# A vision transformer layer on eight cores: a new order for every engine's work

### What does this kernel compute?

```python
h = tok(x, W, b, class_token, pos_embed)          # 16x16 patches -> 196 tokens + class token, 192 wide
h = h + attn(layernorm(h), w_q, w_k, w_v, w_o, rel_emb)
h = h + ffn(layernorm(h), qkv_w, qkv_b, q_norm, k_norm, wg_w, wg0_w, wg1_w, proj_w, proj_b)

def attn(x):                                      # 8 heads of 96
    logits = einsum('bhqd,bhkd->bhqk', q, k) * 96 ** -0.5 + pos_bias
    return einsum('bhsd,hde->bse', softmax(logits) @ v, w_o)

def ffn(x):                                       # 12 heads of 64, a gate for each token and head
    q, k, v = split(x @ qkv_w + qkv_b)
    o = softmax((layernorm(q) * 64 ** -0.5) @ layernorm(k).T) @ v
    gates = 2 shared by softmax, 10 routed by softmax and the top 2, both weighed by softmax(x @ wg0_w) * 2
    return (gates * o) @ proj_w + proj_b
```

### Which lines change?

Only numbers in the order tables change, nearly all of them: the places of the heads, of the fills, of each engine's other items, the lags of each head and image (score, maximum, exponential, reciprocal, scale, turn, copy, mix), and the places of loads and stores. No function, tile, buffer or wait rule differs, and the same instructions are issued in another order. The number of an image is the key, LAST is image 7, and the tables without a key hold for image 0 (and wherever an image has no own entry). The places of image 7's gated heads are spread wider: 67.7 to 103.8 behind the image's start, where they were 42.1 to 59.7.

```diff
--- before.py
+++ after.py
-A_AT = [-0.89, 0.409, 1.563, 2.318, 3.488, 4.696, 5.379, 6.608]
-F_AT = [28.17, 28.171, 30.179, 30.18, 32.026, 32.027, 34.287, 34.288, 35.791, 35.792, 38.222, 38.223]
+A_AT = [-3.041, -0.771, 0.273, 1.83, 2.687, 4.799, 4.831, 6.098]
+F_AT = [28.334, 28.335, 29.49, 29.491, 31.634, 31.635, 33.901, 33.902, 36.091, 36.092, 37.789, 37.79]
...
 F_AT_OF = {
...
     6: {
-        "f": [28.058, 28.059, 30.338, 30.339, 31.857, 31.858, 34.656, 34.657, 36.311, 36.312, 39.76, 39.761],
+        "f": [29.209, 29.21, 31.432, 31.433, 33.89, 33.891, 37.632, 37.633, 40.239, 40.24, 44.007, 44.008],
     },
     LAST: {
-        "f": [42.126, 42.127, 45.396, 45.397, 48.238, 48.239, 53.138, 53.139, 57.134, 57.135, 59.715, 59.716],
+        "f": [67.715, 67.716, 74.215, 74.216, 79.51, 79.511, 87.398, 87.399, 98.225, 98.226, 103.829, 103.83],
     },
...
 FILLS_AT = {
-    "tok": [-154.499, -140.186],
-    "x1t": [-55.15],
-    "v1": [-43.266, -42.567, -40.973, -40.909],
-    "qk1": [-7.825, -3.553, -1.527, 0.027, 1.101, 4.603],
-    "out": [12.538, 13.614],
-    "x2t": [15.698],
-    "qk2": [17.036, 18.717, 18.718, 19.777, 21.188, 22.142],
-    "v2": [23.711, 24.959, 31.073, 31.569],
-    "ft": [27.651, 29.277, 29.659, 32.295, 33.405, 35.379],
-    "proj": [45.445, 46.1],
+    "tok": [-179.346, -147.076],
+    "x1t": [-91.579],
+    "v1": [-64.832, -55.452, -51.426, -47.062],
+    "qk1": [-24.783, -19.408, -14.224, -7.88, -1.387, 1.377],
+    "out": [13.794, 13.818],
+    "x2t": [16.428],
+    "qk2": [17.03, 17.567, 18.037, 19.262, 19.767, 21.914],
+    "v2": [20.821, 22.914, 29.478, 31.128],
+    "ft": [27.808, 27.934, 29.183, 30.275, 34.574, 37.178],
+    "proj": [44.603, 45.621],
 }
...
 FILLS_AT_OF = {
...
     3: {
-        "tok": [-11.074, -11.059],
-        "x1t": [-7.845],
-        "v1": [-4.746, -3.201, -2.561, -1.725],
-        "qk1": [-1.008, 0.47, 0.999, 3.818, 5.18, 5.927],
-        "out": [13.984, 15.83],
-        "x2t": [17.381],
-        "qk2": [19.015, 19.772, 20.13, 20.486, 21.287, 22.169],
-        "v2": [23.108, 24.221, 28.185, 31.178],
-        "ft": [26.659, 29.867, 30.336, 32.314, 35.7, 36.633],
-        "proj": [45.134, 46.315],
+        "tok": [-13.018, -11.519],
+        "x1t": [-6.981],
+        "v1": [-5.099, -2.073, -1.939, -1.024],
+        "qk1": [-0.691, 0.032, 1.205, 2.94, 5.102, 6.362],
+        "out": [14.174, 16.378],
+        "x2t": [18.557],
+        "qk2": [19.641, 20.019, 20.156, 21.963, 22.279, 22.975],
+        "v2": [23.767, 23.803, 28.03, 31.44],
+        "ft": [27.354, 27.613, 29.189, 32.159, 34.745, 35.693],
+        "proj": [45.093, 46.419],
     },
...
     6: {
-        "tok": [-11.175, -10.468],
-        "x1t": [-7.39],
-        "v1": [-4.851, -3.353, -2.508, -1.536],
-        "qk1": [-4.187, -0.345, 1.316, 2.79, 3.411, 5.784],
-        "out": [13.119, 14.443],
-        "x2t": [16.898],
-        "qk2": [18.306, 18.706, 18.883, 19.978, 20.191, 20.752],
-        "v2": [20.657, 22.482, 27.321, 29.634],
-        "ft": [28.537, 28.912, 29.896, 31.536, 34.254, 36.37],
-        "proj": [58.167, 58.832],
+        "tok": [-11.91, -11.024],
+        "x1t": [-7.196],
+        "v1": [-3.839, -3.06, -2.945, -2.334],
+        "qk1": [-3.53, -0.686, 0.688, 2.28, 2.937, 5.236],
+        "out": [13.485, 13.677],
+        "x2t": [16.697],
+        "qk2": [17.745, 18.181, 19.014, 20.028, 20.534, 21.536],
+        "v2": [20.746, 23.918, 29.272, 32.69],
+        "ft": [27.909, 31.023, 31.645, 34.26, 38.056, 39.99],
+        "proj": [68.894, 75.909],
     },
     LAST: {
-        "tok": [-12.4, -10.917],
-        "x1t": [-6.366],
-        "v1": [-4.698, -3.599, -3.166, -1.491],
-        "qk1": [-2.49, -0.2, 1.488, 1.602, 3.998, 4.141],
-        "out": [12.614, 13.252],
-        "x2t": [16.534],
-        "qk2": [21.013, 21.023, 21.544, 23.333, 24.803, 25.552],
-        "v2": [31.74, 32.529, 35.896, 43.112],
-        "ft": [40.546, 41.267, 44.241, 47.822, 50.716, 52.098],
-        "proj": [79.599, 81.885],
+        "tok": [-14.731, -10.975],
+        "x1t": [-5.476],
+        "v1": [-4.705, -3.596, -3.436, -1.977],
+        "qk1": [-2.541, -0.65, 0.283, 2.698, 3.218, 5.831],
+        "out": [15.76, 16.019],
+        "x2t": [20.259],
+        "qk2": [22.78, 23.201, 25.041, 25.275, 27.357, 36.64],
+        "v2": [30.546, 38.106, 57.599, 74.885],
+        "ft": [61.427, 64.233, 68.771, 79.442, 85.483, 89.918],
+        "proj": [164.071, 184.92],
     },
...
 HEADS_ON_PE = {
-    "a": {"turn_p": 2.362, "mix": 4.334, "score": 0.173},
-    "f": {"turn_p": 3.99, "mix": 3.998, "score": 0.684},
+    "a": {"turn_p": 3.684, "mix": 4.602, "score": -0.022},
+    "f": {"turn_p": 2.665, "mix": 4.502, "score": 0.409},
 }
 HEADS_ON_PE_OF = {
...
     ('a', 3): {
-        "turn_p": [2.74, 3.064, 2.931, 1.914, 3.504, 3.294, 3.444, 3.213],
-        "mix": [4.931, 4.328, 4.72, 4.682, 4.572, 4.581, 4.631, 5.186],
-        "score": [0.39, 0.355, 0.419, -0.59, 0.369, 0.505, 0.372, 0.484],
+        "turn_p": [2.499, 3.276, 2.753, 2.165, 3.471, 2.95, 2.483, 3.605],
+        "mix": [3.803, 4.553, 4.07, 4.728, 5.17, 5.326, 4.963, 5.368],
+        "score": [-0.211, 0.015, -0.089, -0.483, 0.842, 0.704, 1.313, 0.616],
     },
...
     ('f', 3): {
-        "turn_p": [3.06, 3.417, 3.54, 3.814, 2.852, 2.946, 3.524, 3.538, 3.533, 3.706, 3.453, 3.453],
-        "mix": [5.173, 3.998, 5.313, 3.998, 4.932, 3.998, 4.746, 3.998, 5.317, 3.998, 5.215, 3.998],
-        "score": [0.669, 0.684, 0.717, 0.684, 0.491, 0.684, 0.326, 0.684, 0.676, 0.684, 0.812, 0.684],
+        "turn_p": [3.614, 4.789, 3.255, 3.793, 2.856, 4.002, 3.56, 3.959, 2.266, 3.81, 3.64, 3.719],
+        "mix": [5.617, 4.502, 4.693, 4.502, 5.208, 4.502, 5.564, 4.502, 4.681, 4.502, 5.783, 4.502],
+        "score": [0.582, 0.409, 1.015, 0.409, 1.3, 0.409, 0.623, 0.409, 0.009, 0.409, 0.289, 0.409],
     },
...
     ('f', 6): {
-        "turn_p": [3.624, 3.79, 3.778, 5.014, 4.068, 4.638, 2.826, 3.764, 2.826, 3.002, 2.557, 3.631],
-        "mix": [7.178, 3.998, 5.955, 3.998, 5.592, 3.998, 4.638, 3.998, 6.423, 3.998, 6.291, 3.998],
-        "score": [1.254, 0.684, 0.969, 0.684, 0.55, 0.684, 1.356, 0.684, 0.267, 0.684, -0.004, 0.684],
+        "turn_p": [4.586, 5.514, 4.865, 5.294, 5.333, 6.169, 3.962, 6.582, 4.501, 5.62, 2.835, 3.54],
+        "mix": [9.304, 4.502, 8.306, 4.502, 8.561, 4.502, 7.704, 4.502, 10.675, 4.502, 11.395, 4.502],
+        "score": [1.295, 0.409, 0.746, 0.409, 1.105, 0.409, 0.562, 0.409, 0.478, 0.409, -0.533, 0.409],
     },
     ('f', 7): {
-        "turn_p": [4.02, 4.513, 3.241, 4.664, 4.741, 6.996, 5.352, 5.663, 5.684, 5.793, 5.05, 7.256],
-        "mix": [7.984, 3.998, 8.189, 3.998, 7.443, 3.998, 8.927, 3.998, 10.664, 3.998, 9.118, 3.998],
-        "score": [-0.497, 0.684, 0.589, 0.684, 0.173, 0.684, 0.181, 0.684, -0.168, 0.684, 1.014, 0.684],
+        "turn_p": [7.264, 10.057, 7.817, 10.474, 6.257, 9.247, 8.422, 9.828, 12.477, 12.907, 9.603, 10.361],
+        "mix": [15.289, 4.502, 13.501, 4.502, 13.892, 4.502, 21.308, 4.502, 19.227, 4.502, 18.166, 4.502],
+        "score": [-3.284, 0.409, -3.007, 0.409, 2.153, 0.409, -1.915, 0.409, -4.385, 0.409, 2.875, 0.409],
     },
...
 DVE_AT_OF = {
...
     LAST: {
-        "new_h": [-12.644, -11.111],
-        "normalise1": [-7.727],
-        "split_lo1": [-7.2],
-        "v_copy": [-5.142, -2.835],
-        "attended": [12.91, 13.969],
-        "normalise2": [16.219],
-        "split_lo2": [19.452],
-        "qk_bias": [21.548, 22.057, 22.483, 24.324, 27.273, 27.734],
-        "v_bias": [32.294, 33.304, 36.608, 43.242],
-        "variance": [23.564, 26.364, 31.547, 36.041],
-        "normalise_qk": [37.553, 39.83],
-        "gate_logits": [41.916],
-        "gates_select": [42.371],
-        "gates_scale": [42.879],
-        "output": [70.261, 74.115],
+        "new_h": [-14.152, -10.891],
+        "normalise1": [-7.94],
+        "split_lo1": [-5.668],
+        "v_copy": [-4.852, -3.967],
+        "attended": [15.105, 17.117],
+        "normalise2": [19.393],
+        "split_lo2": [21.471],
+        "qk_bias": [22.676, 26.344, 28.616, 30.16, 36.453, 50.653],
+        "v_bias": [44.48, 55.744, 67.3, 78.328],
+        "variance": [32.71, 44.257, 45.025, 59.012],
+        "normalise_qk": [60.245, 66.697],
+        "gate_logits": [58.703],
+        "gates_select": [67.798],
+        "gates_scale": [70.954],
+        "output": [121.323, 237.771],
     },
...
 SP_AT = {
-    "load_x": [-23.367],
-    "store": [76.511],
+    "load_x": [2.503],
+    "store": [164.54],
 }
 SP_AT_OF = {
     1: {
-        "load_x": [16.962],
-        "store": [69.989],
+        "load_x": [54.253],
+        "store": [153.358],
     },
...
 SP_ONCE = {
-    "write_distances": [-149.353],
-    "load_w2": [-38.9, -25.499],
-    "read_distances": [-35.167],
-    "load_bqk": [14.953],
-    "load_wo": [-17.932],
-    "load_biases": [8.755],
-    "load_wp": [-9.538],
+    "write_distances": [-139.854],
+    "load_w2": [-81.647, -57.624],
```

(322 more changed lines are left out.)

554 lines of the change are left out of this document (204 added, 350 removed).

### Where does the old version spend its time?

The page is one execution under the profiler, slowest core; times in us unless marked ns, Lnnn a source line. Parts: engine busy times, 40 slices in busy tenths (PEclk is TensorE's granted clock), DMA queues, the critical chain, the costliest instruction groups (busy, mean ns, idle before and its releaser), DMA issues.

```text
span 617.1 us, 12277 instructions; the slowest of 8 cores (610.8 to 617.1 us)
## 1 busy us (share of the span) xinstructions
PE 570.9 (93%) x3894; PEld 485.4 (79%) x3894; DVE 383.7 (62%) x1289; ACT 415.3 (67%) x1248; POOL 257.7 (42%) x240
## 2 busy tenths in 40 slices
PE   5876789989999999999999899999999999999797
PEld 5776777878798878987898778887899778867566
DVE  1636567765676567655687557665686667658721
ACT  2337736787669777686778657787778756964652
POOL 3005535533473337232553327432553345446231
PEclk9886899999999999999999899999999999999757
DMA  7799230030003100120004000040000000000000
GB/s 149 140 122 224 73 77 2 2 77 1 2 2 71 19 1 2 39 50 2 0 2 88 2 2 1 1 89 1 2 1 12 1 1 2 11 2 0 11 1 11
DMA packets 26721, 19.95 MB, mean 32 GB/s; under 512 B 10694, under 2 KB 26075, under 8 KB 26465
## 3 DMA queue, kind: packets, MB, share of 16 engines
q1 hardware_dynamic: 26657, 19.17, 15.6%
HBM read 17.75 MB, written 1.41 MB: 31 GB/s over the span
## 4 chain that ended last, share of the span: by engine, by line
PE 68%; ACT 10%; DVE 6%; SPq 5%; POOL 4%; issue 4%; DMA 3%; ACTq 0%; DVEq 0%
PE bank_q L1388 16%; PE bank_t L1527 9%; PE bank_c L1553 7%; PE bank_q L1459 6%; PE bank_s L1516 6%; PE bank_q L1477 5%; PE bank_s L1505 5%; PE bank_c L1542 4%; PE bank_q L1395 4%; ACT prob L1655 4%; PE bank_q L1366 4%; POOL ss L2102 2%; PE bank_q L1468 2%; ACT late L1642 2%; DMA dist<-dist_ext 2%
## 5 line engine op out<-in xcount | busy, mean ns | idle before, releaser
L2108 POOL TENSOR_TENSOR prob<-prob,rec 99x394 f32<-99x394 f32 x160 | 144.0, 902 | 228.7 <-DVE rec L2003 141.6
L1664 ACT ACTIVATE probt<-bank_t 99x396 f32<-99x396 f32 x160 | 76.9, 501 | 39.5 <-PE bank_t L1527 34.5
L1655 ACT ACTIVATE prob<-bank_s,negmax 99x197 f32<-99x197 f32 x192 | 79.3, 426 | 24.7 <-DVE negmax L1989 21.7
L2102 POOL TENSOR_TENSOR ss<-ss,eps_pow 99x12 f32<-99x12 f32 x32 | 75.2, 2352 | 48.3 <-DVE ss L1900 48.2
L1527 PEld LDWEIGHTS bank_t<-ident,prob 99*99 99x99 f32 x640 | 75.4, 175 | 22.2 <-POOL prob L2108 12.3
L1527 PE MATMUL bank_t<-ident,prob 99*99 99x99 f32 x640 | 86.3, 266 | 6.6 <-POOL prob L2108 6.4
L1989 DVE TENSOR_REDUCE negmax<-bank_s 99x2 f32<-99x394 f32 x96 | 51.3, 564 | 41.0 <-PE bank_s L1516 39.1
L1655 ACT ACTIVATE prob<-prob,negmax 99x197 f32<-99x197 f32 x128 | 57.4, 452 | 12.4 <-DVE negmax L1985 11.5
L1542 PE MATMUL bank_c<-probt,values 99*96 99x198 f32 (+1 forms) x256 | 54.0, 335 | 2.3 <-ACT probt L1664 1.8
L1979 DVE CUSTOM_DVE_ANT_0 prob<-bank_s,dist 99x197 f32<-99x197 f32 x128 | 41.4, 361 | 21.0 <-PE bank_s L1505 10.7
L1388 PE MATMUL bank_q<-w_lo_a,xh 128*99 128x384 f32 (+2 forms) x112 | 47.5, 424 | 5.8 <-DVE xh L1850 2.9
(11 more groups left out here) (143 smaller groups left out, 1299.7 us busy)
## 6 DMA issues: line engine op xcount, KB each, us to landing
ximg<-in_x SPq DMA_DIRECT2D x24, 196.0 KB, 4.1
ximg<-in_x SPq DMA_DIRECT2D x24, 189.0 KB, 5.0
qk<-in_L_ffn_qkv_w SPq DMA_DIRECT2D x1, 1152.0 KB, 12.2
dist<-dist_ext SPq DMA_DIRECT2D x7, 148.0 KB, 7.3
bqk<-in_L_ffn_qkv_b SPq DMA_DIRECT2D x1, 594.0 KB
out<-h1b SPq DMA_DIRECT2D x8, 74.2 KB
out<-h1b SPq DMA_DIRECT2D x8, 73.5 KB
dist<-in_L_tok_W SPq DMA_DIRECT2D x2, 288.0 KB, 4.0
```

The costliest lines, as they stand in the source:

```text
L1655: ins = nc.scalar.activation(prob[n % 4][:, r, 0:SEQ], a, ACT.Exp, bias=negmax[n % 4][:, r:r + 1], accum_out=psumr[n % 4][:, r:r + 1])
L1664: nc.scalar.activation(probt[n % PROBTS][:, :, :].rearrange("p a n -> p (a n)"), bank_t[n % BANKS_T][0:ROWS, 0:2 * COLS], ACT.Copy).then_i ...
L2102: nc.gpsimd.tensor_tensor(b, a, eps_pow[0:ROWS, 0:n], ALU.pow).then_inc(done, 1)
L2108: nc.gpsimd.tensor_tensor(pr, pr, rec[n % 4][:, :].unsqueeze(2).to_broadcast([ROWS, TILES, SEQ]), ALU.mult).then_inc(s_prob, 1)
```

### How fast was the old version?

| | before |
|---|---|
| median of three runs | 617.24 us |
| the profiled execution's own time | 618.88 us |
| span of the slowest core (1), of the fastest (7) | 617.1 us, 610.8 us |
| mean granted TensorE clock, core 1 | 0.953 |
| TensorE matmul busy | 570.9 us (93%), 3894 |
| VectorE busy | 383.7 us (62%), 1289 |
| ScalarE busy | 415.3 us (67%), 1248 |
| GpSimd busy | 257.7 us (42%), 240 |
| TensorE's share of the chain that ended last | 68% |
| mean DMA rate | 32 GB/s |

### What did the forecast say?

The prediction took TensorE to bound the kernel almost everywhere. Its terms, -4 (gap) - 4 (clock) + 2 (late chunk) - 1 (start) and 1 us for the middle, gave 617 - 6 = 611 us, range 599 to 622.

### Did it help?

Faster: a run takes 3.4% less time than it did.

The kernel after takes 595.83 us (median of four runs, 595.55 to 597.69) against 616.73 us before (median of four): ratio 0.9664, 95% interval 0.9634 to 0.9695, some 21 us less. Compared are only runs in which both dies of the chip ran alike; one with a die over 1% slower at a lower clock is left out. The profiled execution took 595.55 us, and its cores span 592.1 to 593.7 us.

The account below looks back on a forecast made before the run.

Parts of the forecast that it names:

- the middle: 110 to 540 us, six images: new lags move them by 3 us at most, either direction; 1 us added in the sum.
- what idle time bounds: From 110 to 540 us TensorE is busy 419.1 of 430 us, so at most 10.9 us of idle can be won.
- the order before has short waits already, and the work is the same: Reason given for 110 to 540 us: the new lags move these six images by 3 us at most.
- The end: Last value projections onward, where the old order runs out of matmuls: 4 us off, 4 more off, 2 us back.
- the gap ahead of image 7's gated heads: Near the end, TensorE short of matmuls: 4 to 6 us of later-placed matmuls fill it, taking 4 us off.
- the halved clock behind it: 28 us at clock 0.50 near the end: staying at full saves some 8 us, even chance, 4 us on average.
- the late chunk of queries and keys: Near the end, the last query-key chunk moves behind image 6's last heads; its normalisation starts later, costing 2 us.
- The start: Slice 48 to 80 us: same chain, with loads of both output weights moved behind the biases; 1 us gained.
- The way to the other side: Late chunk's chain stays exposed, clock halves anyway, new lags cost middle images 5 us: 624 us; slower given 0.22.

### Why was the prediction wrong, and which part of it held?

The prediction said 611 us, 6 us less than before, with a range of 599 to 622, and the kernel took 595.83 us, 21 us less. The direction was right, and the gain was more than three times the forecast.

- **The main cause.** Two thirds of the gain lie in the middle, from which the prediction expected 3 us at most, in either direction, and counted 1 us as a cost. There, 2900 matmuls of core 0 took 416.1 us before and 402.3 us after. With TensorE alone, free of all waits, the old and the new order take 397.4 and 396.6 us for them. So the matmuls cost the same, and the time lost beside them fell from 18.7 to 5.7 us. It was lost in waits: 29 matmuls started over 0.2 us late before, by 14.4 us in all, and 7 after, by 4.0 us. The clock has a small part: core 0 had 3.4 us at half clock in the old middle, worth some 1.4 us, and on five cores that were at full clock in both kernels the gain is 12.5 to 12.6 us. With the new order placed only in the middle, 2800 matmuls of it took 390.2 us, against 401.6 in the old and 388.6 in the new kernel.
- **The step that failed: what idle time bounds.** The prediction read that TensorE was busy for 419.1 of 430 us and concluded that at most 10.9 us could be won there. 18.7 us were lost in the nearly equal stretch, of which the view showed 10.2 us as idle: the matmuls, whose ends are modelled, counted as busy for 405.9 us, and alone they need 397.4. The weight loads told it better. The same 2900 matmuls had 347.19 us of them in 416.13 us (83.4%) before and 346.45 in 402.34 (86.1%) after, and with TensorE alone they are 345.50 us of 397.40 (86.9%). The Trainium skill, "Perfetto Trace Analysis", section "Identifying the Most-Contended Engine", says that matmul busy time isn't a good measure of how close a kernel is to its roofline, since matmuls are pipelined, and names the work done as a share of the peak and the busy share of the weight loads instead. By that rule the trace agrees: the share of matmuls stood at 97.5% in the old middle with 4.5% of its time still to be had.
- **The second half of the same step: "the order before has short waits already, and the work is the same", so the new lags move little.** The short waits were many, and they were what could be won. They were spread over ScalarE, VectorE and GpSimd, and no single step held them. With GpSimd's scaling cut to 16 of 197 columns the old middle took 413.8 us, 2.3 us less, 1.4 of them the clock. Nor does more room at one place of TensorE's order help: with each mix and its copy placed half a unit later the kernel took 645.6 us, and with turns and mixes later on TensorE alone 651.4 us, against 616.8. So the lags were worth far more than 3 us, in both directions. What the new tables bring is, as far as these runs go, that all engines' orders fit each other; that is what is left when single causes fail, and no run shows it by itself. Which of the several hundred places brings how much stays open.
- **The end: the number came out by luck, as its terms did not.** The prediction took 4 us off the gap ahead of image 7's gated heads, where TensorE ran short of work, and 4 off the halved clock behind it, and added 2 for the late chunk of queries and keys, 6 us net. From matmul 3500 on core 0 gained 6.2 us. But the 250 matmuls with the gap in them took 43.0 us before and 43.5 after on core 0 (42.9 to 43.0 and 42.5 to 43.5 over all eight): gap and late chunk together brought nothing, where 2 us were expected. TensorE stood at half clock for 10.2 us of that piece after and 3.8 before, so a shorter gap may have been paid back there; no run separates the two. All of the gain lies in the last 143 matmuls, 29.7 us before and 22.9 after, and it is the clock's: at half for 26.9 us of them before and 3.4 after. The same 143 matmuls in the old order took 21.9 us on one core that had 3.9 us at half clock, in the kernel with only the middle reordered, and in the new order 24.3 to 24.6 us on the five cores with 10.2 us at half. The prediction priced this effect well: 8 us for a clock at full, and in the old order the 143 matmuls took 21.4 us on a core at the full clock throughout. With only an even chance on it the term came out too small by 1 to 3 us. With the new order at the end alone all eight cores had the 22.9 us, so the order does bring the clock back sooner; what in the order does it was not isolated. That kernel as a whole took 614.48 us, since ahead of its new end, where items of the two orders meet, it lost some us again.
- **The start: 1 us expected, some 2 us measured.** The first 600 matmuls took 119.2 to 123.4 us on the eight cores of the old kernel (median 120.5) and 117.7 to 120.2 in the new one (118.7). With the old start unchanged, and only the middle or the end reordered, they took 119.3 to 123.0 us, so the gain comes with the new start. What in it brings the gain is not shown, and the ranges overlap.
- **The way to the other side,** stalls of 5 us in the middle images through new lags, didn't happen with these tables. Its mechanism is real, as the two kernels with moved mixes show: their middles took 27 and 39 us more on core 0, so that its price was far too low. A part of that is the clock, which was at half for 10.2 and 27.3 us of these middles; at the third of a us that each us at half clock costs in the last 143 matmuls (7.8 us more for 23 us of it) that would be some 3 and 9 us, an estimate.

### What carries over to other kernels?

Where an engine is said to be 97% busy with pipelined instructions, the rest isn't all that can be won: run its instructions alone with no waits, stretch by stretch, and compare (here 397.4 against 416.1 us, where the busy time promised 10). A fixed order of several engines is one object; moving one kind of item by a fraction of its step can cost 29 us, and a part of a better order brings only what its borders leave (8 and 2 us of 21 here), so refit all engines together, and judge an order by time of equal work instead of by one wait. Check a term of a forecast the same way: the gap in the chain shrank from 14.5 to 8.2 us here, and the matmuls around it took no less time; and a sum can be right while its terms are not. Behind a stretch in which TensorE runs short of work, see how long the clock stays at half, core by core: the last 143 matmuls, the same work, took 21.4 to 29.7 us with 0 to 26.9 us of them at half clock.

### What did the runs show of the hardware that was not expected?

- In the kernel before the granted clock fell to 0.50 behind the gap ahead of the last image's gated heads and stayed there for 30.7 us in seven of eight cores, although TensorE was busy 29.3 of 31 us by the view. Core 7, in the same execution, had its full clock back after 10.2 us and, 6.9 us later, lost it again for 10.2 us. In the new order all cores were back at 1.0 after 10.2 us, and then lost it once more, three cores for 3.4 us and five for 10.2 us. The two levels are 1.2 and 2.4 GHz. The Trainium skill, "TensorE: Matmul & The Clock Gate", section "What's actually happening", says that the array's default is the throttled state and activity releases it. That agrees with the drop behind the stretch with little work. It does not fit the 30.7 us at half clock with TensorE busy nearly all the time, and there the measurement stands; why the activity did not release the clock, no run here shows.
- The last 143 matmuls, the same work in every kernel, show what the half clock costs, to within 1 us, in either order of the end:

| time at half clock in them | they took | where |
|---|---|---|
| 0 us | 21.4 us | old end, turns and mixes moved in the middle, core 0 |
| 3.9 | 21.9 | old end, middle reordered, core 7 |
| 3.4 | 22.9 | new kernel, core 0 |
| 10.2 | 24.3 | new kernel, core 5 |
| 16.8 | 26.6 | kernel before, core 7 |
| 26.9 | 29.7 | kernel before, core 0 |

- Running alone on zeros, TensorE kept the full clock through 534 us, and the 2900 matmuls of the middle took 397.4 us on each of the eight cores. In the old kernel at work five of eight cores were at the full clock in the middle too, so the 17 us that their middles took longer are not the clock's.
